# Attention loop: queries transposed by VectorE and transfers, projected two steps ahead

## The chip, the cores and the metric

The kernel runs on one core of one Trainium2 chip. The metric is the device time of one execution in microseconds; lower is better. All times below are in µs unless marked ns.

## What is computed

Two layers on `x` of 16 batches of 128 rows of 512 numbers. The first is a cross attention with 16 query heads and 4 key and value heads of 128; the change lies in it alone. The second is a routed block over 256 chosen rows. Cut to what matters:

```python
q = rmsnorm((layernorm(x) @ Wq + bq), qn_w)     # 16 heads of 128
k = rmsnorm((ctx @ Wk + bk), kn_w); v = ctx @ Wv + bv   # 4 heads of 128
p = softmax(q @ k.T * scale + mask)
x = x + (p @ v) @ Wo
h = layernorm(x); score = h @ w_router           # the best 16 rows of a batch
x = x + routed_ffn(h, those rows)
```

## The kernel before

**Stages.** About 0 to 120 µs: keys and values of all 16 batches, stored in DRAM, and the weights of the queries and the output split into a high and a low part. A product of float32 numbers is three matmuls here: high by high, high by low, low by high. From about 120 to 620 µs runs the attention loop, then the routed block until 831 µs.

**Steps.** The attention loop has 64 steps `t = 4b + i`: batch `b`, quad `i` of four heads. Every engine has its own function `attend` that writes out its instructions by hand in the order in which they are issued; engines meet only at semaphores, and each engine and SyncE's queue of transfers takes its instructions strictly in that order. The first and the last batch are written out, the others are a loop. In step `t` TensorE does:

1. `project_q(t+1)`, 12 matmuls of 512 columns into `b_q`;
2. `turn_q(t)`, 4 transposes (L1801) of the normalised queries into `b_qT`;
3. `turn_x(b+1)` when `i` is 2, the transposition of the next batch's rows;
4. `add_y(t-3)`, 12 matmuls (output projection) into `b_y`;
5. `score_quad(t)`, 8 matmuls of 256 columns into `b_scores`;
6. `mix(t-2)`, 3 matmuls of 512 columns into `b_o`.

**The other engines in a step.** A step of the queries passes q_bias (VectorE, adds the bias into `q_row`), squares (ScalarE), the root and the multiplication (GpSimd, `q_norm`, into `q_nrm`), turn_q (TensorE), q_high (ScalarE) and q_low (VectorE, L1358). The scores pass s_mask, s_sum and s_max (VectorE), exps (ScalarE), p_invert (VectorE, the reciprocals of the sums), p_norm (GpSimd), p_turn (VectorE, a transposition within blocks of 32 by 32, L1380), load_p (four transfers of 64 KB on SyncE's queue that put the blocks in their places), p_high (ScalarE) and p_low (GpSimd), and are then ready for `mix` two steps later. The mixed values pass o_high (ScalarE) and o_low (VectorE), for `add_y` in the third step.

**Work that comes once in a batch.** `x_statistics`, `x_norm`, `x_low` for the next batch's rows; `add_residual`, `norm_out` (layernorm of the result, dot product with the router's vector, `score_wide`) and `rank` for the batch before; `k_low`, `v_low` and `base_rows` on GpSimd. `norm_out` stands in step `i` = 3 ahead of p_invert.

## Time and profile before

| | |
|---|---|
| median of 3 runs | 835.23 µs (834.18 to 835.74) |
| the profiled execution, its own time | 833.15 µs |
| its span in the trace | 831.4 µs |
| TensorE busy | 787.2 µs, 95% of the span |
| VectorE busy | 566.4 µs, 68% |
| GpSimd busy | 548.3 µs, 66% |
| ScalarE busy | 470.7 µs, 57% |

The span runs from the first to the last instruction in the trace; the execution's own time has 1.75 µs around it. Busy shares are means over stages with different limits. Matmuls are pipelined, so one of 512 columns has a record of about 0.39 µs while the next starts 0.23 µs after it: what a matmul costs is read from the starts.

### The profile page before, as it was taken

The numbers are of one execution on the slowest core, as the hardware profiler recorded it, in microseconds if no ns is written. First come the engines' busy times: TensorE is split into PE (matmuls) and PEld (weight loads), VectorE is DVE, ScalarE is ACT, GpSimd is POOL, SyncE is SP. The second block draws the span as 40 slices with busy tenths as digits, with TensorE's granted clock in tenths as the row PEclk, the third lists the DMA queues.
The fourth block names the chain that finished last, engine by engine and source line by source line (L and its number), as shares of the span: only waits on it lengthen the run. The fifth ranks groups of instructions, "written<-read, shape, count | busy, mean of one in ns | idle before, by whom it ended". The sixth has DMA issues, their size and how long they took to land. (4 is left out here: it accounts for less than half of the span.)

```text
span 831.4 us, 14178 instructions
## 1 busy us (share of the span) xinstructions
PE 787.2 (95%) x3968; PEld 654.6 (79%) x3968; DVE 566.4 (68%) x1049; ACT 470.7 (57%) x1618; POOL 548.3 (66%) x611
## 2 busy tenths in 40 slices
PE   6999996999999999999999999999987799989997
PEld 4888874888888888888888888888865577877886
DVE  4545455687787787787787787778777688754122
ACT  4555455575675675675665665665654256554440
POOL 2333355677777777776776876876867297756980
PEclk9999997999999999999999999999999899999999
DMA  7666663222322332332332332332254655213620
GB/s 231 200 212 205 200 218 97 60 82 68 103 83 68 102 90 64 101 91 67 95 95 63 96 94 63 98 91 63 76 158 155 231 186 182 103 54 125 204 99 25
DMA packets 85001, 97.66 MB, mean 117 GB/s; under 512 B 8112, under 2 KB 48176, under 8 KB 84976
## 3 DMA queue, kind: packets, MB, share of 16 engines
q1 hardware_dynamic: 84400, 95.52, 37.6%
q0 software_dynamic: 576, 1.84, 0.6%
q8 instruction: 12, 0.20, 0.1%
q14 instruction: 13, 0.11, 0.0%
HBM read 63.77 MB, written 17.30 MB: 98 GB/s over the span
## 5 line engine op out<-in xcount | busy, mean ns | idle before, releaser
L900 POOL TENSOR_TENSOR wp_lo<-raw,wp_hi 128x512 fp32r<-128x512 f32 x88 | 113.9, 1336 | 34.8 <-ACT wp_hi L970 34.8
L1080 ACT ACTIVATE p_row<-s_row,neg_max 128x128 f32<-128x128 f32 x256 | 100.0, 395 | 63.8 <-DVE neg_max L1374 63.7
L824 POOL TENSOR_TENSOR p_row<-p_row,p_inv 128x512 f32<-128x512 f32 x64 | 66.8, 1044 | 98.1 <-DVE p_inv L1389 98.1
L1794 PE MATMUL b_y<-wo_hi,oT_hi 128*128 128x512 f32 x256 | 107.5, 420 | 3.4 <-DVE oT_lo L1278 3.4
L1796 PE MATMUL b_y<-wo_hi,oT_lo 128*128 128x512 f32 x256 | 101.8, 398 | 0.0
L1795 PE MATMUL b_y<-wo_lo,oT_hi 128*128 128x512 f32 x256 | 101.8, 398 | 0.0
L1794 PE MATMUL b_q<-wq_hi,xT_hi 128*128 128x512 f32 x248 | 97.8, 394 | 0.0
L1796 PE MATMUL b_q<-wq_hi,xT_lo 128*128 128x512 f32 x248 | 97.4, 393 | 0.0
L1795 PE MATMUL b_q<-wq_lo,xT_hi 128*128 128x512 f32 x248 | 97.3, 392 | 0.0
L970 ACT ACTIVATE oT_hi<-b_o 128x512 fp32r<-128x512 f32 x64 | 38.4, 599 | 102.2 <-PE b_o L1796 100.3
L856 POOL TENSOR_TENSOR pT_lo<-raw,pT_hi 128x512 fp32r<-128x512 f32 x62 | 81.0, 1307 | 0.9 <-ACT pT_hi L970 0.9
L998 ACT ACTIVATE sq_junk<-q_row 128x128 bf16<-128x128 f32 x256 | 75.7, 298 | 1.9 <-DVE q_row L1353 1.6
L820 POOL TENSOR_TENSOR q_nrm<-q_row,q_rs 128x512 f32<-128x512 f32 x64 | 66.8, 1044 | 6.1 <-POOL q_rs L784 2.2
L1874 PE MATMUL b_scores<-kT,qT_hi 128*128 128x256 f32 x256 | 65.7, 289 | 3.4 <-DVE qT_lo L1358 3.4
L784 POOL TENSOR_TENSOR q_rs<-q_rs,half 128x4 f32<-128x4 f32 x64 | 64.8, 1013 | 5.0
L1875 PE MATMUL b_scores<-kT,qT_lo 128*128 128x256 f32 x256 | 64.3, 284 | 0.0
L970 ACT ACTIVATE wp_hi<-raw 128x2048 fp32r<-128x2048 f32 x24 | 46.1, 1920 | 30.6 <-PE b_y L1796 13.4
L1794 PEld LDWEIGHTS b_y<-wo_hi,oT_hi 128*128 128x128 f32 x256 | 48.5, 189 | 13.1 <-DVE oT_lo L1278 4.3
L1796 PEld LDWEIGHTS b_y<-wo_hi,oT_lo 128*128 128x128 f32 x256 | 48.7, 190 | 11.8
L1364 DVE TENSOR_TENSOR s_row<-b_scores,mask 128x512 f32<-128x512 f32 x64 | 44.0, 688 | 19.5 <-PE b_scores L1875 17.8
L1358 DVE SCALAR_TENSOR_TENSOR qT_lo<-b_qT,qw,qT_hi 128x512 fp32r<-128x512 f32 x64 | 48.0, 751 | 11.6 <-ACT qT_hi L1053 9.2
L1795 PEld LDWEIGHTS b_y<-wo_lo,oT_hi 128*128 128x128 f32 x256 | 48.7, 190 | 8.9
(369 smaller groups left out, 2206.3 us busy)
## 6 DMA issues: line engine op xcount, KB each, us to landing
raw<-raw SPq DMA_DIRECT2D x248, 64.0 KB, 2.1
cx<-in_ctx_dram SPq DMA_DIRECT2D x16, 256.0 KB, 2.7
raw<-in_L_xattn_Wq_dram SPq DMA_DIRECT2D x16, 256.0 KB, 2.7
raw<-in_L_xattn_Wo_dram SPq DMA_DIRECT2D x16, 256.0 KB, 3.2
v_store<-v_out SPq DMA_DIRECT2D x16, 256.0 KB, 3.3
k_store<-k_out SPq DMA_DIRECT2D x16, 256.0 KB, 2.0
xr<-in_x_dram SPq DMA_DIRECT2D x16, 256.0 KB, 3.1
v_raw<-v_store SPq DMA_DIRECT2D x16, 256.0 KB, 3.0
```

The lines of the kernel that those rows point to most:

```text
L784: pool.tensor_tensor(dst, dst, half[:, 0:dst.shape[1]], ALU.pow).then_inc(rooted, 1)
L820: pool.tensor_tensor(q_nrm[:], q_row[:], per_head(q_rs, HD), ALU.mult).then_inc(q_normed, 1)
L824: pool.tensor_tensor(p_row[:], p_row[:], per_head(p_inv, S), ALU.mult).then_inc(p_normed, 1)
L856: pool.tensor_tensor(by_head(pT_lo), pT_in[par].rearrange("p i h s -> p h i s"), by_head(pT_hi).bitcast(fp32), ALU.subtract).then_inc(pT_l ...
L900: last = pool.tensor_tensor(wp_lo[n % NSLOT][:, c, :], raw[RAW_OF[n]][:, c, :], wp_hi[n % NSLOT][:, c, :].bitcast(fp32), ALU.subtract)
L970: return act.activation(dst, src, ACT.Copy)
L998: sq = act.activation(sq_junk[:, h, :], q_row[:, h, :], ACT.Square, accum_out=q_ss[:, h:h + 1])
L1080: e = act.activation(place, row, ACT.Exp, bias=neg_max[:, h:h + 1], accum_out=p_sum[:, h:h + 1])
L1794: pe.matmul(dst, left[0], right[0], start=start, stop=False)
L1795: pe.matmul(dst, left[0], right[1], start=False, stop=False)
L1796: return pe.matmul(dst, left[1], right[0], start=False, stop=stop)
L1874: pe.matmul(b_scores[:, h, :], qT_hi[:, hs], keys, start=True, stop=False)
```

## The change

- From the second batch on, `turn_q` is gone from TensorE. `q_norm` multiplies in place in `q_row`; VectorE transposes it in blocks of 32 by 32 (`q_turn`) into the buffer `q_nrm`, four transfers on SyncE's queue put the blocks in their places (`load_q`), ScalarE makes the high part (`loaded_q_high`) and GpSimd the low part (`q_low`), where it was VectorE. The keys are loaded with their rows in the matching order, and the weight of the queries' norm is folded into that of the keys.
- `project_q` works two steps ahead (`t+2`) instead of one.
- `p_norm` moves from GpSimd to ScalarE, as four multiplications of 128 columns by a value for each row.
- The work of a batch is spread anew: out_norm and row_scores of batch `b-2` to step 0, rank of `b-2` and turn_x to step 1, and x is loaded and its statistics are made two batches ahead. On VectorE all of it stands between p_invert and p_turn. `q_bias` now stands ahead of p_invert and after q_turn.
- The first two and the last two batches are written out (`first`, `second`, `late`, `last`).

Its core:

```diff
+        def ages(kind):
+
+            first, last = kind == "first", kind == "last"
+            return first, last, kind not in ("first", "second"), kind not in ("late", "last")
+
...
+            def load_q(t, par):
+                sp.wait_ge(q_turned, t + 1)
+                for i in range(4):
+                    sp.dma_start(qT_in[par][:, i].rearrange("p h s -> p (h s)"),
+                                 q_tr[32 * i:32 * i + 32].rearrange("d j h s -> d j (h s)")
+                                 ).then_inc(qT_loaded, 16)
+
+            def attend(b, kind="loop"):
+                first, last, has_old, has_far = ages(kind)
                 for i in range(NQUAD):
                     t = NQUAD * b + i
-                    if i == 0 and not first and not last:
-
-                        sp.wait_ge(x_normed, b + 1)
-                        load_x(b + 1)
+                    if (i == NQUAD - 1 or not first) and (i < NQUAD - 1 or not last):
+                        load_q(t + 1, (i + 1) % 2)
+                    if i == 1 and has_old:
+                        store_base(b - 2)
                     if not (first and i == 0) and not (last and i == NQUAD - 1):
                         load_p(t - 1, (i - 1) % 2)
+                    if i == 0 and has_old:
+                        store_h(b - 2)
                     if i == 0 and not last:
...
+                    if i == 1 and has_far:
+                        sp.wait_ge(x_turned, b + 2)
+                        load_x(b + 2)
...
-                wait(pool, q_turned, t)
-                pool.tensor_tensor(q_nrm[:], q_row[:], per_head(q_rs, HD), ALU.mult).then_inc(q_normed, 1)
+                if isinstance(t, int) and t < NQUAD:
+                    wait(pool, q_turned, t)
+                    pool.tensor_tensor(q_nrm[:], q_row[:], per_head(q_rs, HD), ALU.mult).then_inc(q_normed, 1)
+                else:
+                    pool.tensor_tensor(q_row[:], q_row[:], per_head(q_rs, HD), ALU.mult).then_inc(q_normed, 1)
+
+            def q_low(t, par):
+                pool.wait_ge(qT_hi_done, t + 1)
+                pool.tensor_tensor(by_head(qT_lo), qT_in[par].rearrange("p i h s -> p h i s"),
+                                   by_head(qT_hi).bitcast(fp32), ALU.subtract).then_inc(qT_lo_done, 1)
...
-            def attend(b, first, last):
+            def attend(b, kind="loop"):
+                first, last, has_old, has_far = ages(kind)
                 for i in range(NQUAD):
                     t = NQUAD * b + i
+                    if i == 1 and first:
+                        x_norm_stat(1)
+                    if i == 2 and first:
+                        v_low(b)
+                    if i < NQUAD - 1 or not last:
+                        q_norm(t + 1)
+                    if i == NQUAD - 1 and has_far:
+                        x_norm_stat(b + 2)
+                    if not first:
+                        q_low(t, i % 2)
+                    if i == 0 and not first:
+                        k_low(b)
+                    if i == 1 and has_old:
+                        base_rows(b - 2)
+                    if i == 2 and not first:
+                        v_low(b)
+                    if last and i == NQUAD - 1:
+                        p_norm(t - 1)
+                    if not (first and i < 2):
+                        p_low(t - 2, i % 2)
+                    if i == 1 and first:
+                        keys_over(pool)
                     if last and i == 2:
-
                         pool.wait_ge(h_stored, 16 * BPJ)
-                        pool.wait_ge(x_normed, NB)
+                        pool.wait_ge(x_turned, NB)
                         pool.wait_ge(kT_hi_done, NB)
                         pool.wait_ge(kT_lo_done, NB)
                         gather_rows(0)
-                    if i == 1 and not last:
-                        x_norm_stat(b + 1)
-                    if i == 2:
-                        v_low(b)
                     if i == NQUAD - 1 and not first:
                         out_stat(b - 1)
-                    if first and i < NQUAD - 1:
-                        q_norm(t + 1)
-                    if not (first and i == 0):
-                        p_norm(t - 1)
-                    if not (first and i < 2):
-                        p_low(t - 2, i % 2)
-                    if not (first and i < NQUAD - 1) and not (last and i == NQUAD - 1):
-                        q_norm(t + 1)
-                    if i == 1 and first:
-                        keys_over(pool)
-                    if i == NQUAD - 1 and not first:
-                        base_rows(b - 1)
-                    if i == NQUAD - 1 and not last:
-                        k_low(b + 1)
...
             def q_high(t):
                 act.wait_ge(q_turned, t + 1)
                 wait(act, scored, t)
-                act.activation(qT_hi[:], b_qT[:], ACT.Copy, scale=qw[:, 0:1]).then_inc(qT_hi_done, 1)
+                copy(qT_hi[:], b_qT[:]).then_inc(qT_hi_done, 1)
+
+            def loaded_q_high(t, par):
+                act.wait_ge(qT_loaded, 64 * (t - NQUAD + 1))
+                wait(act, scored, t)
+                copy(by_head(qT_hi), qT_in[par].rearrange("p i h s -> p h i s")).then_inc(qT_hi_done, 1)
...
+            def p_norm(t):
+                act.wait_ge(p_inverted, t + 1)
+                for h in range(QUAD):
+                    last = act.activation(p_row[:, h, :], p_row[:, h, :], ACT.Copy, scale=p_inv[:, h:h + 1])
+                last.then_inc(p_normed, 1)
+
...
+            def attend(b, kind="loop"):
+                first, last, has_old, has_far = ages(kind)
                 for i in range(NQUAD):
                     t = NQUAD * b + i
                     if first and i == NQUAD - 1:
                         keys_over(act)
                     if not (first and i < NQUAD - 1):
                         o_high(t - 3)
-                    if i == 2:
+                    if i == 2 and not first:
                         v_high(b)
-                    if (first and i < NQUAD - 1) or (last and i == NQUAD - 1):
+                    if first:
                         q_high(t)
+                    else:
+                        loaded_q_high(t, i % 2)
                     if first and i < NQUAD - 1:
                         squares(t + 1)
                     if not (first and i == 0):
                         exps(t - 1, last and i == NQUAD - 1)
+                    if i == 2 and first:
+                        v_high(b)
                     if not (first and i < 2):
                         p_high(t - 2, i % 2)
-                    if not (first and i < NQUAD - 1) and not (last and i == NQUAD - 1):
-                        q_high(t)
-                    if i == 2 and not last:
+                    if i == 1 and not last:
                         x_high(b + 1)
-                    if not (first and i < NQUAD - 1) and not (last and i == NQUAD - 1):
-                        squares(t + 1)
+                    if not (first and i == 0) and not (last and i == NQUAD - 1):
+                        p_norm(t - 1)
+                    if not (first and i < 2) and not (last and i >= 2):
...
             def q_bias(t, quad, bank=b_q):
                 dve.wait_ge(q_projected, t + 1)
-                wait(dve, q_normed, t)
+                if isinstance(t, int) and t <= NQUAD:
+                    wait(dve, q_normed, t)
+                else:
+                    dve.wait_ge(q_turned, t)
                 dve.tensor_tensor(q_row[:].rearrange("p h d -> p (h d)"), bank[:],
                                   bq_row[:, quad * W:(quad + 1) * W], ALU.add).then_inc(q_biased, 1)
             def q_low(t):
                 dve.wait_ge(qT_hi_done, t + 1)
-                dve.scalar_tensor_tensor(qT_lo[:], b_qT[:], qw[:, 0:1], qT_hi[:].bitcast(fp32),
-                                         ALU.mult, ALU.subtract).then_inc(qT_lo_done, 1)
+                low(qT_lo[:], b_qT[:], qT_hi[:]).then_inc(qT_lo_done, 1)
+
+            def q_turn(t):
+                dve.wait_ge(q_normed, t + 1)
+                if isinstance(t, int) and t == NQUAD:
+                    dve.wait_ge(q_turned, t)
+                else:
+
+                    dve.wait_ge(qT_loaded, 64 * (t - NQUAD))
+                dve.transpose(q_tr, q_row[:].rearrange("p h (j d) -> p j h d", j=4)).then_inc(q_turned, 1)
             def s_mask(t):
...
-            def attend(b, first, last):
+            def attend(b, kind="loop"):
+                first, last, has_old, has_far = ages(kind)
                 for i in range(NQUAD):
                     t = NQUAD * b + i
                     if first and i == NQUAD - 1:
                         keys_over(dve)
                     if not (first and i < NQUAD - 1):
                         o_low(t - 3)
-                    if i == 1 and not last:
-                        x_norm(b + 1)
-                    if i == NQUAD - 1 and not first and not last:
-                        norm_out(b - 1)
-                    if (first and i < NQUAD - 1) or (last and i == NQUAD - 1):
+                    if i == 1 and first:
+                        x_norm(1)
+                    if first:
                         q_low(t)
+                    if (i == NQUAD - 1 or not first) and not (last and i == NQUAD - 1):
+                        q_turn(t + 1)
+                    if not (first and i < 2) and not (last and i >= 2):
+                        q_bias(t + 2, (i + 2) % NQUAD, b_y if first and i == 2 else b_q)
                     if not (first and i == 0):
                         p_invert(t - 1)
-                    if last and i == NQUAD - 1:
-                        norm_out(b - 1)
-                    if first and i == 1:
-                        q_bias(3, 3)
-                    if not (first and i < NQUAD - 1) and not (last and i == NQUAD - 1):
-                        q_bias(t + 1, (i + 1) % NQUAD)
-                    if not (first and i < NQUAD - 1) and not (last and i == NQUAD - 1):
-                        q_low(t)
-                    if i == 2 and not last:
-                        x_low(b + 1)
-                    if first and i == 1:
-                        dve.wait_ge(w_hi, 2 * NB)
-                        dve.wait_ge(w_lo, 2 * NB)
-                    if not (first and i == 0) and not (last and i == NQUAD - 1):
-                        p_turn(t - 1)
-                    if i == 0 and not last:
-                        x_statistics(b + 1)
-                        dve.wait_ge(x_stats, b + 2)
-                    if last and i == 0:
+                    if i == 0 and has_old:
+                        out_norm(b - 2)
+                        row_scores(b - 2)
+                    if i == 0 and last:
                         dve.wait_ge(kT_hi_done, NB)
                         dve.wait_ge(kT_lo_done, NB)
                         select_rows(0)
-                    if last and i == 1:
+                    if i == 1 and has_old:
+                        rank(b - 2, b_qT)
+                    if i == 1 and last:
                         number_rows(0)
+                    if i == 1 and not first and not last:
+                        x_low(b + 1)
+                    if i == 2 and has_far:
+                        x_statistics(b + 2)
+                        dve.wait_ge(x_stats, b + 3)
+                    if i == NQUAD - 1 and not first:
+                        x1_statistics(b - 1)
+                    if i == NQUAD - 1 and has_far:
+                        x_norm(b + 2)
+                    if i == NQUAD - 1 and not first:
+                        dve.wait_ge(x1_stats, b)
+                    if not (first and i < 2) and not (last and i == NQUAD - 1):
+                        p_turn(t - 1)
+                    if i == 2 and has_far:
+                        x_moments(b + 2)
                     if i == 2 and not first:
                         add_residual(b - 1)
-                        dve.wait_ge(x1_stats, b)
                     if i == NQUAD - 1 and not first and not last:
-                        rank(b - 1)
+                        x1_moments(b - 1)
+                    if i == 0 and first:
+                        x_statistics(1)
+                        dve.wait_ge(x_stats, 2)
                     s_mask(t)
-                    if i == 0 and not last:
-                        x_moments(b + 1)
-                    if i == 2 and not first:
+                    if i == 0 and first:
+                        x_moments(1)
+                    if i == NQUAD - 1 and last:
                         x1_moments(b - 1)
                     s_sum(t)
                     if last and i == NQUAD - 1:
...
-            def attend(b, first, last):
+            def attend(b, kind="loop"):
+                first, last, has_old, has_far = ages(kind)
                 for i in range(NQUAD):
                     t = NQUAD * b + i
                     if last and i == 0:
-                        pe.wait_ge(picks_made, NB - 2)
+                        pe.wait_ge(picks_made, NB - 3)
                         pe.wait_ge(xT_lo_done, NB)
                         find_places(0)
-                    if not (first and i < NQUAD - 1) and not (last and i == NQUAD - 1):
-                        project_q(t + 1, b if i < NQUAD - 1 else b + 1, (i + 1) % NQUAD)
-                    turn_q(t)
+                    if first:
+                        turn_q(t)
                     if first and i < 2:
                         project_q(i + 2, 0, i + 2, (b_y, b_q)[i], banks=2)
-                    if i == 2 and not last:
+                    elif first and i == 2:
+                        project_q(t + 2, b + 1, 0, b_y, banks=2)
+                    elif not (last and i >= 2):
+                        project_q(t + 2, b if i < 2 else b + 1, (i + 2) % NQUAD, banks=2 if first else 1)
+                    if i == 1 and not last:
                         turn_x(b + 1)
+                    if i == 1 and has_old:
+                        spread_scores(b - 2, b + 1, b_qT)
                     if last and i == 1:
                         find_rows(0)
                     if not (first and i < NQUAD - 1):
                         add_y(t - 3, b if i == NQUAD - 1 else b - 1, (i + 1) % NQUAD)
-                    if i == NQUAD - 1 and not first and not last:
-                        spread_scores(b - 1, b + 2)
                     score_quad(t, b, i)
                     if not (first and i < 2):
                         mix(t - 2, b if i >= 2 else b - 1, (i + 2) % NQUAD)
```

## Rows read from the trace of the kernel before

**Rows 1.** The stretches view: one batch of the loop, all engines.

```profile
...
169.42:200.46 31.04, 31.04 (x163) 26.18 (x162) 24.65 (x48) 19.86 (x81) 23.28 (x27) 1.00 0.30 85
...
```

**Rows 2.** TensorE's timeline over one step: start, duration, line, operation.

```profile
...
406.89 0.40 PE L1794 MATMUL b_q<-wq_hi,xT_hi 128*128 128x512 f32 x1
...
409.39 0.40 PE L1796 MATMUL b_q<-wq_hi,xT_lo 128*128 128x512 f32 x1
409.63 0.60 PE L1801 MATMUL b_qT<-ident,q_nrm 128*128 128x128 f32 x4
...
410.30 0.39 PE L1795 MATMUL b_y<-wo_lo,oT_hi 128*128 128x512 f32 x1
...
412.86 0.32 PE L1874 MATMUL b_scores<-kT,qT_hi 128*128 128x256 f32 x1
...
414.56 0.40 PE L1794 MATMUL b_q<-wq_hi,xT_hi 128*128 128x512 f32 x1
...
```

**Rows 3.** Groups by form, 280 to 600 us: busy, mean ns, idle before.

```profile
...
L1080 ACT ACTIVATE p_row<-s_row,neg_max 128x128 f32<-128x128 f32 x164 | 63.9, 391 | 43.7 <-DVE neg_max L1374 43.7
L856 POOL TENSOR_TENSOR pT_lo<-raw,pT_hi 128x512 fp32r<-128x512 f32 x42 | 54.6, 1301 | 0.0
L998 ACT ACTIVATE sq_junk<-q_row 128x128 bf16<-128x128 f32 x168 | 49.7, 298 | 0.2
...
L820 POOL TENSOR_TENSOR q_nrm<-q_row,q_rs 128x512 f32<-128x512 f32 x41 | 42.7, 1041 | 4.0 <-POOL q_rs L784 1.6
L784 POOL TENSOR_TENSOR q_rs<-q_rs,half 128x4 f32<-128x4 f32 x42 | 42.5, 1013 | 3.3
...
L1358 DVE SCALAR_TENSOR_TENSOR qT_lo<-b_qT,qw,qT_hi 128x512 fp32r<-128x512 f32 x42 | 31.5, 751 | 7.0 <-ACT qT_hi L1053 5.3
...
L1380 DVE STREAM_TRANSPOSE raw<-p_row 128x512 f32<-128x512 f32 x42 | 29.5, 702 | 0.0
...
L970 ACT ACTIVATE pT_hi<-raw 128x512 fp32r<-128x512 f32 x41 | 25.2, 616 | 0.0
...
L1412 DVE CUSTOM_DVE_ANT_0 dot_junk<-h_row,wr_row 128x512 bf16<-128x512 f32 x10 | 6.9, 692 | 0.3
...
L1415 DVE COPY score_wide<-score 128x128 f32<-128x128 f32 x10 | 2.3, 228 | 0.3
...
```

**Rows 4.** The timeline of VectorE, from the mask to the values' low part.

```profile
...
414.06 0.69 DVE L1364 TENSOR_TENSOR s_row<-b_scores,mask 128x512 f32<-128x512 f32 x1 [0.70 <-PE b_scores L1875]
...
416.12 0.68 DVE L1278 TENSOR_TENSOR oT_lo<-b_o,oT_hi 128x512 fp32r<-128x512 f32 x1
...
```

**Rows 5.** Timeline of the DMA queue of SyncE, one block of four transfers.

```profile
...
405.32 2.52 SPq L651 DMA_DIRECT2D raw<-raw  x4
...
```

**Rows 6.** The transfers view, 166 to 600 us: KB, us to landing.

```profile
...
raw<-raw SPq DMA_DIRECT2D x224, 64.0 KB, 2.1
...
xr<-in_x_dram SPq DMA_DIRECT2D x13, 256.0 KB, 3.1
...
```

**Rows 7.** The timeline in the last batch, where VectorE and GpSimd overlap.

```profile
...
614.01 1.41 DVE L1412 CUSTOM_DVE_ANT_0 dot_junk<-h_row,wr_row 128x512 bf16<-128x512 f32 x1
...
614.84 1.73 POOL L856 TENSOR_TENSOR pT_lo<-raw,pT_hi 128x512 fp32r<-128x512 f32 x1
...
615.47 1.18 DVE L1415 COPY score_wide<-score 128x128 f32<-128x128 f32 x1
...
```

**Rows 8.** The timeline of TensorE in the first batch.

```profile
...
140.41 0.80 PE L1794 MATMUL b_o<-pT_hi,v_hi 128*128 128x512 f32 x1 [2.44 <-POOL pT_lo L856]
...
```

**Rows 9.** The timeline of TensorE in the last batch.

```profile
...
610.37 0.66 PE L1801 MATMUL b_qT<-ident,q_nrm 128*128 128x128 f32 x4 [1.34 <-POOL q_nrm L820]
611.66 0.50 PE L1794 MATMUL b_y<-wo_hi,oT_hi 128*128 128x512 f32 x1 [0.64 <-DVE oT_lo L1278]
...
613.13 0.63 PE L1796 MATMUL b_y<-wo_hi,oT_lo 128*128 128x512 f32 x1
...
616.11 0.28 PE L1874 MATMUL b_scores<-kT,qT_hi 128*128 128x256 f32 x1
...
```

118 lines of the change are left out of this document (74 added, 44 removed).

## The prediction

> **What bounds the kernel.** I read the stretches view first, because the change lies in one stage. One batch of the attention loop lasts 31.04 µs, and TensorE is busy for all of it, at its full clock; VectorE is busy 24.65, GpSimd 23.28 and ScalarE 19.86 [rows 1]. No other engine has to be faster here: they only have to stay in time. The timeline of TensorE then gives what each piece costs, by the starts [rows 2]. The projection runs from 406.89 to 409.63: 2.74. One matmul starts 0.24 ahead of the transposes. From the transposes at 409.63 to the second matmul of the output projection at 410.30 are 0.67, of which 0.23 are the first matmul's own; so the four transposes cost 0.44 to 0.45. The output projection then takes 412.86 - 409.63 - 0.45 = 2.78, scores and mix 414.56 - 412.86 = 1.70. The step is 7.67.
>
> **What goes.** Without the transposes the step is 7.22. Between the gap of the first batch [rows 8] and those of the last step [rows 9] lie 59 steps without one, 4 to 62, and each loses 0.45: 26.6 µs. This is the one large term, and TensorE gives it only if nothing else comes late in a step of 7.22. So I lay out the new step; 0 is the start of its projection.
>
> **VectorE.** The output projection starts at 2.74, the scores at 5.52. The mask follows the scores' start by 414.06 - 412.86 = 1.20 [rows 2, 4], so it starts at 6.72. The values' low part starts 416.12 - 414.06 = 2.06 after the mask [rows 4]: at 1.56 of the next step, and ends at 2.24. The output projection wants it at 2.74: margin 0.5 (0.95 before). Then q_turn, new, priced as p_turn, 0.70 [rows 3]: to 2.94. q_bias waits for the projection too, which is done about then: 0.69 (the mask's size) to 3.63; p_invert to 3.8. VectorE gives up q_low, 0.75 [rows 3], for q_turn, 0.70, so its sum does not change: 24.6 of a batch of 4 x 7.22 + 0.6 (turn_x and the scores' transposition) = 29.5. That is 83%.
>
> **ScalarE.** Its exps start at 1.7, when the maxima are made, and take 4 x 0.39 [rows 3] to 3.3; p_high 0.62 to 3.8. The high part of the queries costs the same as p_high and fits ahead of 1.7. p_norm is new there and no row shows it. It is four instructions of 128 columns: nearest are the squares with 0.30 each, and the exps with 0.39 [rows 3]. Below it is bounded by a fourth of a copy of 512, 4 x 0.15. So 0.6 to 1.56; I take 4 x 0.25 = 1.0, to 4.8. Squares 4 x 0.30 to 6.0. Sum of a batch: 19.9 + 4 x 1.0 = 23.9 of 29.5.
>
> **GpSimd.** It gives p_norm, 1.04, and takes the queries' low part, priced as the one of the probabilities, 1.30 [rows 3]: +0.26 a step, 24.3 of 29.5. From the squares' end its root (1.01), the multiplication (1.04) and 0.4 for the short addition and the waits take 2.45 [rows 3]: 6.0 + 2.45 = 8.45, which is 1.2 of the next step; VectorE comes for it at 2.24. Low part of the queries to 2.6, one work of a batch (1.3) to 3.9, p_low to 5.2; the mix wants that at 6.5.
>
> **The ring.** Because `q_row` is a single buffer and p_invert now stands behind q_bias, one chain closes on itself in each step: q_turn 0.70, q_bias 0.69, p_invert 0.18, p_norm 1.0, squares 1.2, GpSimd 2.45, and 0.3 for six handoffs: 6.5, or 7.1 with p_norm at its dear end. That is below 7.22. It is the closest of all margins.
>
> **SyncE's queue.** The issue of four transfers takes 2.52 [rows 5]. With load_q it is 5.04 of 7.22, and with six other transfers of a batch (about 0.45 each) 22.9 of 29.5. load_q is issued from 2.94 to 5.5 and its last part lands 2.1 after its issue began, at about 7.0 [rows 6]; ScalarE wants it at 0.7 to 1.1 of the next step. load_p follows at p_turn's end, 5.5 to 8.0. What stands behind it in the queue is late next: the load of x in step 1 starts at about 8.5 and needs 3.1 [rows 6], 11.6, that is 3.8 of step 2 (step 1 is 0.6 longer). VectorE's x_statistics stand there at 3.8. So this fits without a margin.
>
> **The work of a batch.** In the loop of before, out_norm and the row's scores run while GpSimd idles, so the dot product takes 0.69 and the copy 0.23 [rows 3]. They now stand in step 0 from 3.8, while GpSimd has k_low and p_low till 5.2 or 5.6. In the last batch such a meeting is on record: dot product 1.41, copy 1.18, and p_low 1.73 where it takes 1.30 alone [rows 7]. The Trainium skill (SBUF — State Buffer, "Who interferes with whom") has the rule: a VectorE copy in a two-port mode, or an instruction with two inputs in SBUF, shares a port pair with GpSimd, an exclusive lock for the whole instruction. The trace agrees in direction. By the rule the new place is dear and the old one free: the term for it below stays; were there no such lock, that term would be nothing and the sum 808.
> By the rows VectorE loses 0.72 + 0.95 = 1.7, so p_turn ends at 7.5 in place of 5.8 and the mask is at 7.6, 0.9 late. The low part of the values then ends at 3.2 of step 1, where the output projection, behind turn_x, wants it at 3.3: TensorE sees nothing yet. But load_p is later too, and with it the load of x: about 5.2 of step 2. There x_statistics, p_turn, the residual and the mask follow in a row; the mask comes 0.8 late, more than the margin of 0.5: about 0.3 of TensorE. Bounds for a batch: 0 (x lands in time) and 1.1 (all lateness is paid); 14 batches: 0 to 15. I take 0.2, so 2.8.
>
> **The ends.** In step 2 of the first batch the second early projection needs x of batch 1 earlier, and q_bias(3) and p_norm come later than before; mix(0) already waited 2.44 for p_low [rows 8]. I follow the new order by the same durations and find mix(1) 0.9 later, with one projection more behind it: +0.9 (0 to 3). The projection that this takes from step 62 gives almost nothing, since the step then waits for the low part of the values: 2.24 instead of 2.74, -0.4. Step 63 has TensorE idle 1.34 for the queries and 0.64 for the values, and the clock falls after it: matmuls last 0.63 in place of 0.39 [rows 9]. One of these two waits goes: -1.3 (-2.1 to -0.5; the clock may still fall, now in step 62 too). After it out_norm and the row's scores stand ahead of the last p_invert: +0.4.
>
> **The sum.** -26.6 + 2.8 + 0.9 - 0.4 - 1.3 + 0.4 = -24.2. Made against the profiled execution, 833.15, that is 809.0; the median of the runs is 835.23, 2.1 above it, so 811.0. With all terms at the good end it is 806, with all at the bad end about 826.
>
> **Rivals.**
> - *TensorE stays the bound with small stalls, 811* (806 to 816). For it: every margin above is positive. Chance 0.62.
> - *The work of a batch costs nearly all its lateness*, about 1.1 x 14: 823 (817 to 828). For it: the meeting in rows 7 and that x lands without a margin. Against it: two steps later all is caught up. Chance 0.17.
> - *SyncE's queue becomes the bound.* If two blocks side by side stretch the issue from 2.52 to 3.3, the queue needs 8 x 3.3 + 2.7 = 29.1 a batch, and with its waits about 30.4: 14 x 0.65 is gained, 826. Against it: the DMA engines are busy 30% in a batch [rows 1]. Chance 0.07.
> - *The ring closes above 7.67: slower.* One mechanism: p_norm on ScalarE. It decides when p_norm's four pieces and their handoff pass 7.67 - 5.5 = 2.2, 0.55 for a piece; at 0.7 a piece each step is 8.3, and 60 x 0.6 gives 871; at 0.6 a piece, 849. Nothing in rows 3 is that dear for 128 columns. Chance 0.06.
> - *No change*: the transposes hide behind something that the starts do not show, and the step stays 7.67: 835. Against it: the starts of rows 2. Chance 0.03; the rest, 0.05, are mixtures near 830.
>
> Runs of before spread over 1.6, about 0.2%, which is what can be told from no change. Faster 0.91, same 0.03, slower 0.06. The range for 8 in 10 takes the first and most of the second case: 805 to 823.
>
> **What the profile would show.** No b_qT transposes on TensorE after about 150; a batch at 29.5 to 29.8 instead of 31.04; TensorE at 99 to 100% there; load_q's transfers as many again. p_norm on ScalarE between 0.15 and 0.39 a piece. In step 0 the dot product and the copy above 0.69 and 0.23. If TensorE waits, it is for the low part of the values in step 2 or 3. The prediction is wrong if TensorE waits in every step for the low part of the queries or for the bias read of b_q (the ring), or if the x load comes a whole step late.

## The result and the profile after

The changed kernel takes 830.57 µs (median of 5 runs, 829.80 to 832.13) where the kernel before takes 835.23 (5 runs, 832.59 to 835.82): ratio 0.9952, 95% interval 0.9931 to 0.9972. It is faster, by 4.7 µs. The forecast was 24 µs, with 805 to 823 as the range: right in direction, wrong in size by a factor of five.

The profiled execution took 832.13, its span 830.3. To see where the time went I compared the starts of TensorE's scores, tile by tile; tile `t` is the quad of step `t`. Tile 3: 149.32 before, 153.25 after, so the first batch is 3.9 later. Tile 61: 599.61 and 592.70, so between the two the loop has gained 10.8. Tile 63: 616.11 and 609.46, 0.3 of it lost. First matmul of the routed part: 635.19 and 632.94, another 4.4 lost. End of the span: another 1.2 lost (its length from there is 196.2 before and 197.4 after, and 196.6 to 198.3 in the other runs below; the cause was not looked for). The sum is 3.9 - 10.8 + 0.3 + 4.4 + 1.2 = -1.0, as the profiled times differ (833.15 and 832.13). Runs of one kernel differ by 2 to 3, so the medians show more.

"A batch" below is the mean distance of the scores over tiles 11 to 59, 12 batches: 31.04 before, **30.35 after**. Its four steps, each from the scores of the tile before to its own, are 7.19, 8.04, 7.24 and 7.88. Steps 0 and 2 are at the 7.2 foreseen; step 1 should be 7.7, since x and the scores are turned there, and step 3 should be 7.2. So step 1 is 0.3 too long and step 3 is 0.7 too long.

The stretches view of one batch of the changed kernel, to set beside [rows 1]:

```profile
...
404.50:434.90 30.40, 30.14 (x146) 24.57 (x145) 26.29 (x49) 24.51 (x95) 24.54 (x28) 1.00 0.45 121
...
```

TensorE, which had no gap, now idles 0.26 in it. (The columns are those of [rows 1]: window, TensorE, its weight loads, VectorE, ScalarE, GpSimd, clock, DMA share, GB/s.) VectorE is busy 1.6 more, ScalarE 4.7 more and GpSimd 1.3 more, in a shorter batch. Groups by form, 280 to 600 µs, of the changed kernel, to set beside [rows 3]:

```profile
...
L1136 ACT ACTIVATE p_row<-p_row,p_inv 128x128 f32<-128x128 f32 x172 | 54.8, 390 | 3.3 <-DVE p_inv L1461 3.3
...
L892 POOL TENSOR_TENSOR pT_lo<-raw,pT_hi 128x512 fp32r<-128x512 f32 x43 | 57.7, 1342 | 15.0 <-ACT pT_hi L1014 15.0
...
L1488 DVE CUSTOM_DVE_ANT_0 dot_junk<-h_row,wr_row 128x512 bf16<-128x512 f32 x11 | 18.5, 1683 | 0.4
...
L1483 DVE TENSOR_SCALAR h_row<-x,mv,rstd 128x512 f32<-128x512 f32 x11 | 12.7, 1150 | 0.0
L1402 DVE TENSOR_SCALAR xr<-xr,mv,rstd 128x512 f32<-128x512 f32 x9 | 11.5, 1274 | 0.0
...
```

The normalization of the probabilities on ScalarE has 390 ns a piece in the records; the four follow each other so closely that they take 1.27 together. GpSimd's low part takes 1.30 as before, but for step 0, where it takes 1.49. The copy behind the dot product, which the prediction had at 1.18, takes 0.23 as before. The dot product has gone from 692 to 1683 ns, and two operations that the prediction did not price have doubled. The same two lines in the kernel before:

```profile
...
L1409 DVE TENSOR_SCALAR h_row<-x,mv,rstd 128x512 f32<-128x512 f32 x10 | 5.4, 538 | 0.0
L1341 DVE TENSOR_SCALAR xn<-xr,mv,rstd 128x512 f32<-128x512 f32 x10 | 5.4, 537 | 0.0
...
```

That is 0.99 + 0.61 + 0.74 = 2.3 µs of VectorE a batch. What VectorE and ScalarE now wait for, same view:

```profile
...
L1014 ACT ACTIVATE pT_hi<-raw 128x512 fp32r<-128x512 f32 x42 | 26.4, 628 | 11.9 <-DMA raw<-raw 11.8
...
L1394 DVE BATCH_NORM_STATS2 bn<-xr 128x6 f32<-128x512 f32 x9 | 6.3, 695 | 11.5 <-DMA xr<-in_x_dram 11.5
...
L1431 DVE STREAM_TRANSPOSE q_nrm<-q_row 128x512 f32<-128x512 f32 x42 | 29.7, 707 | 7.0 <-POOL q_row L851 6.9
...
```

11.8 µs in 42 high parts for the probabilities' transfers, 11.5 in 9 for x, 6.9 in 42 for GpSimd's product ahead of q_turn. Step 2 in VectorE's timeline: the statistics of x wait 1.32, and block transpose, residual, mask and in the end the values' low part come later with them:

```profile
...
418.11 0.69 DVE L1394 BATCH_NORM_STATS2 bn<-xr 128x6 f32<-128x512 f32 x1 [1.32 <-DMA xr<-in_x_dram]
418.94 0.71 DVE L1452 STREAM_TRANSPOSE raw<-p_row 128x512 f32<-128x512 f32 x1
...
419.63 0.65 DVE L1471 TENSOR_TENSOR x<-b_y,x_res 128x512 f32<-128x512 f32 x1
420.21 0.68 DVE L1436 TENSOR_TENSOR s_row<-b_scores,mask 128x512 f32<-128x512 f32 x1
...
422.24 0.68 DVE L1340 TENSOR_TENSOR oT_lo<-b_o,oT_hi 128x512 fp32r<-128x512 f32 x1
...
```

TensorE loses time in three places. The first two, in its timeline:

```profile
...
418.99 0.50 PE L1889 MATMUL b_o<-pT_hi,v_hi 128*128 128x512 f32 x1
...
422.98 0.51 PE L1889 MATMUL b_y<-wo_hi,oT_hi 128*128 128x512 f32 x1 [0.26 <-DVE oT_lo L1340]
...
```

The mix of step 2 stood behind scores whose last matmul began at 418.76; it began at 418.99 with a matmul of 0.50 in place of 0.40. The output projection of step 3 waits for the values' low part: from the last matmul of the projection (422.34) to it are 0.64, where 0.23 is the pace.

The third place is the mix of step 0, which takes the probabilities of the tile of step 2 in the batch before; by the starts of the scores its time counts in step 1. The last matmul ahead of it began at 403.48:

```profile
...
402.19 1.49 POOL L892 TENSOR_TENSOR pT_lo<-raw,pT_hi 128x512 fp32r<-128x512 f32 x1
...
402.55 1.67 DVE L1488 CUSTOM_DVE_ANT_0 dot_junk<-h_row,wr_row 128x512 bf16<-128x512 f32 x1
...
403.73 0.50 PE L1889 MATMUL b_o<-pT_hi,v_hi 128*128 128x512 f32 x1
...
```

The low part that this mix needs ends at 403.68. Its high part had ended at 401.10, but GpSimd first made the low parts of the queries and of the keys, and then took 1.49 for this one beside the dot product. Set beside the loop without any wait (29.30 a batch, below), the means of batches 3 to 14 give 0.23 for the mix of step 0, 0.21 for the mix of step 2 and 0.47 for the output projection of step 3; the rest of the 1.05 is in pieces of 0.05 and less.

### The profile page after: what moved, and what is told of

The parts are those of the page before. It is cut to its first block and busy times, and to the rows that moved or that the text cites. A ratio compares the mean times of both kernels' runs of the same rounds, so it can differ in the third digit from the quotient of the medians.

```text
span 830.3 us, 14165 instructions
## 1 busy us (share of the span) xinstructions
PE 775.9 (93%) x3728; PEld 633.8 (76%) x3728; DVE 587.5 (71%) x1049; ACT 542.0 (65%) x1866; POOL 565.6 (68%) x609
## 5 line engine op out<-in xcount | busy, mean ns | idle before, releaser
L892 POOL TENSOR_TENSOR pT_lo<-raw,pT_hi 128x512 fp32r<-128x512 f32 x62 | 83.2, 1342 | 24.7 <-ACT pT_hi L1014 24.7
L1891 PE MATMUL b_q<-wq_hi,xT_lo 128*128 128x512 f32 x244 | 95.4, 391 | 0.0
L1890 PE MATMUL b_q<-wq_lo,xT_hi 128*128 128x512 f32 x244 | 95.4, 391 | 0.0
L1136 ACT ACTIVATE p_row<-p_row,p_inv 128x128 f32<-128x128 f32 x248 | 79.0, 390 | 8.4 <-DVE p_inv L1461 8.3
L1889 PEld LDWEIGHTS b_y<-wo_hi,oT_hi 128*128 128x128 f32 x256 | 49.0, 191 | 29.9 <-DVE oT_lo L1340 19.8
L851 POOL TENSOR_TENSOR q_row<-q_row,q_rs 128x512 f32<-128x512 f32 x60 | 62.4, 1041 | 4.7
L1452 DVE STREAM_TRANSPOSE raw<-p_row 128x512 f32<-128x512 f32 x62 | 43.8, 707 | 16.5 <-ACT p_row L1136 14.1
L1889 PEld LDWEIGHTS b_q<-wq_hi,xT_hi 128*128 128x128 f32 x244 | 46.1, 189 | 10.1
```

The costliest lines, as they stand in the source:

```text
L892: pool.tensor_tensor(by_head(pT_lo), pT_in[par].rearrange("p i h s -> p h i s"), by_head(pT_hi).bitcast(fp32), ALU.subtract).then_inc(pT_l ...
L1136: last = act.activation(p_row[:, h, :], p_row[:, h, :], ACT.Copy, scale=p_inv[:, h:h + 1])
L1889: pe.matmul(dst, left[0], right[0], start=start, stop=False)
L1890: pe.matmul(dst, left[0], right[1], start=False, stop=False)
L1891: return pe.matmul(dst, left[1], right[0], start=False, stop=stop)
```

## Experiments

Each is an edit of the changed kernel. All ratios are to the kernel before, run beside it on the same chip. It had medians of 833.3 to 834.2 there and 835.23 beside the changed kernel, so a gain over the changed kernel comes out 1 to 2 larger from the medians than from the ratios; the length of a batch does not have this uncertainty. Theories at the start: P, VectorE's work of a batch is slowed beside GpSimd; Q, the load of x is late; R, the ring through ScalarE's p_norm is too long.

**The load of x ahead of the transfers of the probabilities.** In SyncE's order of step 1:

```diff
+                    if i == 1 and has_far:
+                        sp.wait_ge(x_turned, b + 2)
+                        load_x(b + 2)
                     if i == 1 and has_old:
                         store_base(b - 2)
```

> The changed kernel, with one edit on SyncE's queue: in step 1 the load of x for two batches ahead is issued ahead of load_p instead of behind it. Theory Q (the wait of x_statistics for x, 1.32 us in step 2, makes the mask of step 2 late, and with it the low part of the values in step 3): the wait goes, the step from the scores of quad 2 to those of quad 3 falls from 7.95 to about 7.5, a batch from 30.38 to 29.9, the kernel by about 6. Theory P (VectorE's work of a batch, slowed by GpSimd, is what makes the chain late): the wait for x goes, but step 3 keeps most of its excess; a batch falls by 0.1 to 0.3, the kernel by 1 to 4. Theory R (ScalarE's p_norm, 1.28 for four pieces, closes the ring too late): no change.

832.68, ratio 0.999 (0.9979 to 1.0001), where the changed kernel has 0.9952: the edit costs 3 µs. A batch is 30.57. VectorE in step 2:

```profile
...
415.43 0.66 DVE L1394 BATCH_NORM_STATS2 bn<-xr 128x6 f32<-128x512 f32 x1
...
417.87 0.71 DVE L1452 STREAM_TRANSPOSE raw<-p_row 128x512 f32<-128x512 f32 x1 [1.78 <-ACT p_row L1136]
...
```

The statistics of x wait for nothing now, and the very next instruction, p_turn, waits 1.78 for ScalarE's p_norm, which stands behind the high part. That waits for its transfer, 15.5 in 42 where it was 11.8: the load of x now delays it. Q alone falls, and none of the three theories had foreseen a loss. Behind one lateness stands another.

**A short dot product.** Over 128 of 512 columns; the scores of the rows are cut by this.

```diff
-dve.tensor_tensor_reduce(dot_junk[:], h_row[:], wr_row[:], ...
+dve.tensor_tensor_reduce(dot_junk[:, 0:P], h_row[:, 0:P], wr_row[:, 0:P], ...
```

> The changed kernel, but the router's dot product runs over the first 128 of 512 columns, so that three quarters of it are left out and other rows may be chosen. VectorE has 1.2 us less beside GpSimd in step 0. Theory P: p_turn and the mask of step 0 come 1.2 earlier, all behind it too; the excess of 0.35 at the scores of quad 1 goes and some of the 0.77 at quad 3; a batch falls by 0.6, the kernel by about 8. Theory Q: only as far as the load of x starts earlier, about 0.3 a batch, 4 in all. Theory R: under 0.1 a batch.

825.77, ratio 0.991 (0.9892 to 0.9927). A batch is 29.93, with steps of 7.19, 7.99, 7.19 and 7.56. P holds in part: the gain is 0.42 where it had 0.6, and 0.32 of it is in step 3, not in step 1. And the quarter of the work does not take a quarter of the time.

```profile
...
L1488 DVE CUSTOM_DVE_ANT_0 dot_junk<-h_row,wr_row 128x128 bf16<-128x128 f32 x11 | 14.0, 1273 | 0.4
...
```

**One head of p_norm.** ScalarE normalizes one of four heads.

```diff
-                for h in range(QUAD):
+                for h in range(1):
```

> The changed kernel, but ScalarE divides only the first of four heads by its sum in steps 0 to 61 (the others are left as they are): p_norm falls from 1.28 to 0.39 a step. Theory R: the ring and all behind p_norm come 0.9 earlier in each step, the batch falls by about 1.0 to 29.4, the kernel by 13 to 14. Theories P and Q: ScalarE idles longer before the mixed values and the maxima; only what p_turn waited for (0.6 in step 1) comes earlier, with it the load of x: a batch falls by 0.3 or less, the kernel by at most 4.

828.96, ratio 0.9945 (0.9929 to 0.9962). A batch stays at 30.34. R falls: 0.9 less of ScalarE in each step changes the loop by nothing; the wait moves to the load of x (18.3 in 9 in place of 11.5). TensorE's two steps from tile 61 to tile 63 are 3.1 shorter here for another reason, which the next run shows.

**The last batch.** In step 63 the moments, the normalization and the scores of batch 14 ahead of the last mask, GpSimd's out_stat(14) ahead of p_low.

```diff
                     if i == NQUAD - 1 and not first:
                         dve.wait_ge(x1_stats, b)
+                    if last and i == NQUAD - 1:
+                        x1_moments(b - 1)
+                        out_norm(b - 1)
+                        row_scores(b - 1)
```

> The changed kernel with the last step's order altered: VectorE makes the moments, out_norm and the row's scores of batch 14 ahead of the last mask, in a stretch in which it idled 3.8, and GpSimd takes the root ahead of p_low. All theories of the loop: the loop is as it was. The wait of 4.06 of TensorE for the transposition of the scores behind the last turn of the probabilities falls to about 0.9 (the low part of the values): 2 to 3 us off the kernel. If that wait only covered another one, the kernel is the same.

830.72, ratio 0.9954 (0.9938 to 0.9969): no gain, where 2 to 3 were expected. What the edit answers to is, in the changed kernel's TensorE timeline of the end:

```profile
...
596.63 0.50 PE L1889 MATMUL b_y<-wo_hi,oT_hi 128*128 128x512 f32 x1 [2.13 <-DVE oT_lo L1340]
...
605.02 0.80 PE L1889 MATMUL b_y<-wo_hi,oT_hi 128*128 128x512 f32 x1 [2.13 <-DVE oT_lo L1340]
...
615.77 0.45 PE L2017 MATMUL b_xT<-ident,score_wide 128*128 128x128 f32 x1 [4.06 <-issue]
...
```

The turning of the scores of batch 14 begins 4.06 after the last work, because they are made behind the maxima of tile 63; the wait for the low part of the values, 0.64 in [rows 9], is 2.13 in steps 62 and 63, and in step 63 the matmul behind it shows 0.80.

With the edit the wait of 4.06 is 0.87, but waits of 0.50 for the probabilities' low part and 1.57 for the values' low part take its place. The routed part starts at 631.30 in place of 632.94, and of these 1.64 only 0.33 lie behind the scores of tile 63. The other 1.3 is TensorE's clock. The stretches view from tile 61 to tile 63 (TensorE busy, granted clock, DMA share, GB/s), the changed kernel first and then this run:

```profile
...
592.70:609.46 16.76, 12.50 (x48) 0.80 0.57 157
...
592.92:608.15 15.23, 10.98 (x47) 0.89 0.59 149
...
```

In parts of these steps a matmul of 512 columns lasts 0.63 in place of 0.39, at the lower of two clocks (1.2 in place of 2.4 GHz). The granted clock of the two steps is 0.90 in the kernel before, 0.80 in the changed one and 0.89 to 1.00 in the edited ones, and the two steps take 16.5, 16.8 and 13.7 to 16.1. The same waits of 2.13 stand ahead of them at a clock of 0.89 as of 1.00; what decides between them is open. A difference of up to 3 µs at the end of the loop is therefore no sign of an edit's effect, and the length of a batch is the better measure: the granted clock from tile 3 to tile 59 is 1.00 in every run.

**A new theory, C: the chain of the probabilities.** The dot product alone is 0.4 a batch. I followed one tile from its mask to its mix, over four engines and the queue, in the timeline of the changed kernel:

```profile
...
405.03 0.65 DVE L1436 TENSOR_TENSOR s_row<-b_scores,mask 128x512 f32<-128x512 f32 x1
...
407.16 0.40 ACT L1129 ACTIVATE p_row<-s_row,neg_max 128x128 f32<-128x128 f32 x1 [1.32 <-DVE neg_max L1446]
...
410.24 1.27 ACT L1136 ACTIVATE p_row<-p_row,p_inv 128x128 f32<-128x128 f32 x4
...
411.64 0.71 DVE L1452 STREAM_TRANSPOSE raw<-p_row 128x512 f32<-128x512 f32 x1 [0.57 <-ACT p_row L1136]
...
412.55 2.51 SPq L661 DMA_DIRECT2D raw<-raw  x4
...
416.62 0.63 ACT L1014 ACTIVATE pT_hi<-raw 128x512 fp32r<-128x512 f32 x1 [0.57 <-DMA raw<-raw]
...
417.63 1.30 POOL L892 TENSOR_TENSOR pT_lo<-raw,pT_hi 128x512 fp32r<-128x512 f32 x1
...
```

Mask 405.03, exponentials 407.16, normalization 410.24, block transpose 411.64, transfers 412.55, high part 416.62, low part 417.63 to 418.93, mix 418.99: 13.96, of which 4.07 lie between the start of the transfers' issue and their use. In time would have been 418.88, right behind the scores: 13.85 after this mask. But this mask is late itself. It starts 2.38 after its scores (402.65); where nothing holds VectorE, as in step 3, it is 1.15. So the chain has 1.2 of slack, the work of a batch ahead of the mask uses all of it, and what is added beyond that comes out at TensorE. Over batches 3 to 13 the masks of steps 0 to 3 start 2.38, 1.59, 2.24 and 1.15 after their scores, and the low part of the probabilities is ready 0.05, 0.93, 0.05 and 0.40 ahead of its mix: two tiles of four have nothing left, the other two have caught up. The chain also holds waits for engines that do other work first, such as 0.38 between the high part's end and the low part. S is the rival: the second block of transfers crowds the queue.

**A quarter of the queries' transfers.**

```diff
             def load_q(t, par):
                 sp.wait_ge(q_turned, t + 1)
-                for i in range(4):
+                for i in range(4 if isinstance(t, int) and t < NQUAD + 2 else 1):
```

> Left out: from the seventh block of queries on, three of the four transfers that bring the turned queries (a quarter of them arrives). Theory C (the chain of the probabilities, from the mask through the block transpose and its transfer to the mix, takes 13.9 us where two steps give about 14.2, so whatever else stands before the block transpose comes out at TensorE): the transfers of the probabilities start right behind their transpose and are not held by those of the queries, so a batch stays at 30.3 to 30.4 and the time at 829 to 831. Theory S (the second block of transfers crowds SyncE's queue or the DMA engines, so the probabilities and x land late): with three of four gone a batch falls to 29.6 to 29.8 and the time to 820 to 823.

827.42, ratio 0.9927 (0.9912 to 0.9943). A batch is 30.07: between the two theories. What S names is worth at least 0.28 a batch, since a quarter of the transfers is still there. The waits for transfers fall from 11.8 and 11.5 to:

```profile
...
L1017 ACT ACTIVATE pT_hi<-raw 128x512 fp32r<-128x512 f32 x42 | 26.4, 628 | 9.3 <-DMA raw<-raw 9.2
...
L1397 DVE BATCH_NORM_STATS2 bn<-xr 128x6 f32<-128x512 f32 x9 | 6.3, 695 | 8.2 <-DMA xr<-in_x_dram 8.2
...
```

The landing of a part hardly changes (the median is 2.2 in both, for x 2.7 and 2.6). In step 1 the block of the probabilities is issued 0.17 earlier behind its block transpose, since SyncE's queue is free, and the statistics of x start 0.30 earlier.

**A quarter of the probabilities' transfers**, the same edit in load_p:

> Left out: three of the four transfers that bring the turned probabilities (a quarter of them arrives). This shortens the chain by about 1.9 us and the load of x, which stands behind these transfers, starts 1.9 us earlier. Theory C: the waits of TensorE in steps 2 and 3 (0.25 and 0.41 a batch) go, a batch is 29.6 to 29.8 and the time 819 to 823. Theory P (only VectorE's slow dot product and normalization beside GpSimd): the batch stays at 30.2 to 30.4, 829 to 831.

816.12, ratio 0.979 (0.9777 to 0.9804). A batch is 29.39. Both waits for transfers are gone, and the dot product is as slow as ever (1586 ns):

```profile
...
L1014 ACT ACTIVATE pT_hi<-raw 128x512 fp32r<-128x512 f32 x43 | 26.5, 617 | 0.0
...
L1394 DVE BATCH_NORM_STATS2 bn<-xr 128x6 f32<-128x512 f32 x9 | 6.0, 663 | 0.0
...
L1488 DVE CUSTOM_DVE_ANT_0 dot_junk<-h_row,wr_row 128x512 bf16<-128x512 f32 x11 | 17.4, 1586 | 0.4
...
```

The gain is larger than C had (29.6 to 29.8, 819 to 823). C's lateness is gone: the low part of the tile of step 0 is now ready 0.40 ahead of its mix. With a block that lands 1.9 earlier the slow dot product costs TensorE nearly nothing. But the edit also issues the load of x earlier, so it does not divide the gain between the chain and the load of x. The load of x ahead of time with the probabilities left where they are was not tried.

**The dot product and the normalization of x over 128 columns.**

> Left out: the dot product and the normalization of x work on 128 of 512 columns. Beside the short dot product (29.96 a batch) the normalization of x in step 3 falls from 1.27 to about 0.4, so the moments of the residual and GpSimd's root behind them are 0.9 earlier. Theory P: TensorE loses nothing more in step 0, a batch is 29.8 to 29.9, the time 822 to 825. Theory C: step 3 has no wait that hangs on it, the batch is as with the short dot product alone, 29.96, the time 825 to 827.

824.10, ratio 0.9888 (0.9873 to 0.9903). A batch is 29.81: 0.12 below the short dot product alone, so C's 29.96 is wrong by a little, and P's figure (29.8 to 29.9) is right. The normalization fell only from 1274 to 1072 ns, not to 0.4.

**Both of these and the quarter of the probabilities.**

> Left out: the dot product and the normalization of x work on 128 columns, and a quarter of the turned probabilities arrives. If the port (P) and the chain of the probabilities (C) are together all that the loop lost, a batch is at the bare 29.3 to 29.5 and the time 815 to 818. If something else holds TensorE, the batch stays above 29.7 and a wait is left in its timeline that names it.

814.07, ratio 0.977 (0.9756 to 0.9783). A batch is 29.30, each within 0.01, and TensorE has no gap in it. This is TensorE's bare work. The changed kernel loses 30.35 - 29.30 = 1.05 a batch.

**The scores of a batch in step 1**, where the ranking stood; turned and ranked in step 2. All work is done.

```diff
                     if i == 0 and has_old:
                         out_norm(b - 2)
-                        row_scores(b - 2)
...
                     if i == 1 and has_old:
+                        row_scores(b - 2)
+                    if i == 2 and has_old:
                         rank(b - 2, b_qT)
```

> Only an order is changed, all work is done: the dot product and the copy of the row's scores stand in step 1 where the ranking stood (GpSimd idles there from 409.0 to 409.94), the scores are turned on TensorE in step 2 and ranked there, where VectorE idles 1.3 us. Theory P: the dot product takes about 0.7 to 1.0 in place of 1.68, the block transpose of step 0 ends some 1.5 us earlier, a batch is 29.8 to 30.0 and the time 823 to 826. Theory C alone (the place of the work in the order is what counts, not the port): the same gain of step 0, but as much is lost in step 1 and 2, where the ranking and the dot product now stand ahead of the block transposes; the batch stays at 30.3 and the time at 829 to 831.

822.27, ratio 0.9845 (0.982 to 0.987), 8 µs below the changed kernel. A batch is 29.79, with steps of 7.18, 7.87, 7.32 and 7.42. The gain came as P had it, but not for its reason. The timeline of GpSimd and VectorE in the new place:

```profile
...
402.54 1.29 POOL L869 TENSOR_TENSOR x<-x,h_row 128x512 f32<-128x512 f32 x1
...
403.06 1.32 DVE L1488 CUSTOM_DVE_ANT_0 dot_junk<-h_row,wr_row 128x512 bf16<-128x512 f32 x1
...
403.79 1.74 POOL L892 TENSOR_TENSOR pT_lo<-raw,pT_hi 128x512 fp32r<-128x512 f32 x1
...
404.42 1.20 DVE L1491 COPY score_wide<-score 128x128 f32<-128x128 f32 x1
...
405.54 0.68 DVE L1340 TENSOR_TENSOR xT_lo<-b_xT,xT_hi 128x512 fp32r<-128x512 f32 x1
...
```

Dot product and copy take 2.5 here and took 1.9 in step 0. Yet they stand better. The mask of step 0 starts 1.15 after its scores again, and the low part of its tile is ready 0.70 ahead of the mix. In step 1 the chain has some air (p_turn waited 0.57 for p_norm there at 411.64). The ranking and the turning of the scores were moved with them, and the run does not divide the gain. What is left above 29.30 is mostly the mix of step 0, still 0.14 late, and step 3.

**The scores in step 1, and a short dot product.**

> Left out: the dot product works on 128 of 512 columns, in its new place in step 1 (there dot product and copy took 1.32 + 1.20 beside GpSimd, no less than the 1.68 + 0.23 in step 0, and yet a batch fell from 30.35 to 29.79). Place theory: step 1 has the slack for them, so shortening brings little more: a batch of 29.6 to 29.8, 820 to 822. Port theory: their length still comes out at TensorE, a batch falls to 29.4, 816 to 818.

816.27, ratio 0.9793 (0.978 to 0.9807). A batch is 29.38. So the length of the dot product still comes out at TensorE, 0.41 a batch, also in the better place: the air in step 1 is not enough for 2.5. Port and place both count.

**Two queues.** Two of the four transfers of the probabilities are issued by ScalarE behind its squares.

```diff
+            def load_p(t, par):
+                act.wait_ge(p_turned, t + 1)
+                for i in range(2, 4):
+                    act.dma_start(pT_in[par][:, i]...
```

> Only the queue is changed, all work is done: two of the four transfers of the turned probabilities are issued by ScalarE behind its squares, two by SyncE as before. Theory C: the last part lands about 1.2 us earlier and the load of x is issued 1.2 us earlier, a batch is 29.6 to 29.9, the time 819 to 825. Rival: the issue costs ScalarE its time (up to 2 x 0.63 a step) and its wait for the transpose holds the high part of the values, oT_hi; then TensorE waits for oT_lo in each step, a batch is 31 or more and the time above 840.

833.27, ratio 0.9987 (0.9971 to 1.0004); a batch is 30.55. ScalarE's timeline:

```profile
...
405.79 1.48 ACTq L1142 DMA_DIRECT2D raw<-raw  x2
...
407.37 0.60 ACT L1014 ACTIVATE oT_hi<-b_o 128x512 fp32r<-128x512 f32 x1 [2.79 <-issue]
...
```

The gain that C had (819 to 825) is not there. It is the rival in a milder form, which had above 840. ScalarE waits for the transpose and issues until 407.27, and its next work, the high part of the values, is 2.79 behind the last. VectorE waits for it next, 7.7 µs in 42 in the groups view.

**The first batch.** GpSimd multiplies tile 3 ahead of the values' low part, VectorE takes the reciprocal ahead of the bias of tile 4.

> Only step 2 of the first batch is changed: GpSimd multiplies query tile 3 ahead of the low part of the values, and VectorE takes the reciprocal ahead of the bias of tile 4. If the 3.9 us that the first batch costs come from this order, mix(0) starts about 2 us earlier, the scores of tile 3 at 150.5 to 151.5 in place of 153.25, and the time is 828 to 829.5. If they come from the transfers of x and of the probabilities, the start moves by less than 0.5 and the time stays at 830 to 831.

830.32, ratio 0.9952 (0.9934 to 0.9969). In the changed kernel, bias and mix stood late:

```profile
...
142.73 0.69 DVE L1417 TENSOR_TENSOR q_row<-b_y,bq_row 128x512 f32<-128x512 f32 x1 [6.69 <-POOL q_nrm L849]
...
143.90 0.57 PE L1889 MATMUL b_o<-pT_hi,v_hi 128*128 128x512 f32 x1 [4.22 <-POOL pT_lo L892]
...
146.17 0.69 DVE L1394 BATCH_NORM_STATS2 bn<-xr 128x6 f32<-128x512 f32 x1 [2.67 <-DMA xr<-in_x_dram]
...
```

VectorE had waited 6.69 for GpSimd. With the edit the mix is 2.4 earlier, and all of it is lost to the next wait, so that tile 3's scores are at 154.20, later than without the edit, where 150.5 to 151.5 were expected:

```profile
...
141.51 0.50 PE L1891 MATMUL b_o<-pT_hi,v_hi 128*128 128x512 f32 x1 [3.56 <-POOL pT_lo L892]
...
145.70 0.70 DVE L1394 BATCH_NORM_STATS2 bn<-xr 128x6 f32<-128x512 f32 x1 [5.90 <-DMA xr<-in_x_dram]
...
```

In this batch x is loaded behind a 1 MB piece of a weight.

**The first batch, and its load of x ahead of that piece.**

> The new order of step 2 of the first batch, and in that batch alone the load of x for batch 2 ahead of the probabilities' transfers and of the 1 MB weight piece behind which it stood; all work is done. The new order alone moved mix(0) from 143.90 to 141.51, but VectorE then waited 5.90 for this x. If the first batch's loss has just these two causes, in series, the scores of tile 3 start at 148.5 to 149.5 in place of 153.25, and the time is 4 us below that of the changed kernel, 826 to 827.5. If something else holds it (the third projection ahead, the values' parts), the start stays above 151.5 and the time above 829.

824.55, ratio 0.9893 (0.9878 to 0.9908). Tile 3 at 149.34: the 3.9 are all back, and the median fell by 6.0, by the ratios 4.9, where 4 were expected. Tile 61 is 4.1 earlier (588.58), tile 63 7.0 (602.45). The 2.9 between them are TensorE's clock in steps 62 and 63, 1.00 here where the changed kernel had 0.80:

```profile
...
588.58:602.45 13.87, 9.53 (x47) 1.00 0.55 147
...
```

**Everything with the two queues** (scores in step 1, two queues, first order, last batch):

> The scores in step 1, the two queues, the order of the first batch and the statistics of the last batch ahead in step 63, all together; all work is done. If the four gains add (5 to 6, 7, 2 and 1.5 us from 830.6), the time is 814 to 817. If the issue on ScalarE holds it up, it is above 830 whatever the others bring.

827.00, ratio 0.9901 (0.9873 to 0.9928), a batch 30.20, where 814 to 817 were expected if all gains added. Its ScalarE line behind the issue has again a gap of 2.38. Without the two queues, and with the load of x of the first batch, 12 less:

> The scores in step 1, the two edits of the first batch, and the statistics of the last batch ahead in step 63; all work is done. The parts so far gave 8.3 (scores in step 1), 1.6 (last batch) and, if the first batch is understood, 4: 830.6 less 13 to 14, so 816 to 818. If they overlap (the loop takes back what the first batch gains), 819 to 822.

**814.66 (813.39 to 817.04), ratio 0.9773 (0.9759 to 0.9786).** It beats both kernels with all work done: 19 µs below the one before, run beside it (833.71), and 15 to 16 below the changed one. A batch is 29.80, still 0.5 above the bare 29.30.

**The mask of step 2 ahead of the residual**, on top of that:

> As e14_four_orders, and the mask of step 2 ahead of the residual on VectorE; all work is done. If the low part of the values is late in step 3 because of the mask, nothing changes in the sum of the two and the batch stays at 29.8: same time as e14_four_orders within 1. If the mix waits for the chain that begins at the mask, it starts 0.6 earlier only for the exps when the residual is behind the maxima, which it is not: again no change. A gain above 1 us would show that TensorE's bank of scores, which the mask frees, is what step 3 waits for.

814.79, ratio 0.9782 (0.9763 to 0.9801). No change, as expected; a batch is 29.71.

## Why the prediction was wrong

- **The bare loop: right.** The 7.22 a step was 7.19, and TensorE's bare batch, foreseen at 29.5, is 29.30. Where the work that comes once in a batch and the transfers are cut short, tile 61 comes 25.2 nearer to tile 3 than in the kernel before, where 58 x 0.45 = 26.1 was foreseen. In the last kernel with all work done it is 19.3, in the changed one 10.8.
- **The work of a batch: here the prediction failed.** "Bounds for a batch: 0 (x lands in time) and 1.1 (all lateness is paid) ... I take 0.2." Measured: 1.05, and 14 x 1.05 = 14.7 in place of 2.8. The upper bound was right and was the value to take. Three things stood behind the small value.
  - The one route that was followed was right in kind and a little short: x late, so the mask of step 2 late, so the values' low part late in step 3. Foreseen were 1.4 for x, 0.8 for the mask and "about 0.3 of TensorE"; measured were 1.32, 1.1 and 0.47. The 0.2 is below even that 0.3.
  - The route to the mix was left out. It had a margin of 1.3 ("p_low to 5.2; the mix wants that at 6.5") which was not reworked for the late masks; measured are 0.05 in two tiles of four, and 0.44 of TensorE a batch. GpSimd's product of the queries ended 2.0 to 2.8 into a step, not at 1.2, which pushes its low parts back. "Two steps later all is caught up" holds for the tiles of steps 1 and 3 and not for those of 0 and 2, whose masks start 1.1 to 1.2 late.
  - VectorE's loss was put at 1.7 in step 0, 0.7 for the dot product and 0.95 for the copy. Measured are 1.0 for the dot product, 0.6 for the normalization of the residual, which kept its old price, and nothing for the copy. The sum of 1.6 is right by luck. The 0.7 for the normalization of x in step 3 was missing.
- **The load of x:** "fits without a margin" held for the loop without the work of a batch; with it the wait of 1.3 was foreseen. It was one of two waits in parallel, so putting it right alone brought nothing.
- **The transfers: right.** From the first issue of a block at 2.94 to the landing of its last part at 7.0 were 4.06 in the prediction; from the first issue to ScalarE's start are 4.07.
- **The ring: right.** p_norm takes 1.27 (I took 1.0, in bounds), and without three quarters of it the loop is the same.
- **SyncE's queue as the bound: right to give it little.** The issue stays at 2.5 a block; three quarters of the extra transfers cost 0.28 a batch, in part because they hold the queue.
- **The first batch: +0.9 foreseen, +3.9 measured**, above the bound of 3. The order and the load of x behind a 1 MB piece are the causes, in series: the order alone brought nothing, both together brought all of it; the load of x alone was not tried. The load was not in my account.
- **The end: -0.4 - 1.3 + 0.4 foreseen, +0.3 and +4.4 measured.** The +0.3 is the clock, which the prediction had named as a risk: at a granted clock of 1.00 the two steps take 13.87, 2.6 less than in the kernel before, and at 0.80 they take 2.9 more than that. Of the +4.4, 3.2 stand ahead of the first output projection behind tile 63 and 1.2 are the slower matmuls of that projection. I counted the 0.4 of VectorE that stands ahead of the last reciprocal, and not that TensorE's queue has the scores' turning ahead of its next work. But the turning is not the whole cause: moved ahead, it gave back 0.3, since the low parts were late as well. That rest is open.
- **The rival "the work of a batch costs nearly all its lateness"** had the mechanism and a chance of 0.17. With the true ends (3.0 and 6.0 more) it would have given 832.

By the Trainium skill (SBUF — State Buffer, "Who interferes with whom") the lock of the shared port pair is held for a whole instruction. The fence of the scores in step 1 agrees in detail: GpSimd's operation ends at 403.83 and the dot product at 404.38, 0.55 later; GpSimd's next one takes 1.74 instead of 1.30, and the copy, 0.23 by itself, ends at 405.62, just after that one's end at 405.53.

## What to carry over

When the bound engine is made faster, add up each chain that closes over several steps, from the engine's output to its next use, transfers included, and set it against the steps it has. Then put every delay that you already expect at its start, and see what slack is left at its end. If that is within a few tenths, take the upper bound of every delay on it; then look for a place where the chain waits anyway, and put the work of a batch there. A wait that vanishes is worth something only if the wait behind it is shorter: try both together. Before a microsecond or two of the whole time is put down to an edit, look at the granted clock of the stretches that the edit does not touch.
